# A gated transformer's last layer: the row maximum's sign is turned on ScalarE instead of VectorE

## The chip, the cores and the metric

The kernel runs on one core of a Trainium2 chip. The metric is the device time of one execution in microseconds (us), as the median of several runs. A core has five engines that run side by side, each with its own list of instructions: TensorE (PE), VectorE (DVE), ScalarE (ACT), GpSimd (POOL) and SyncE (SP). They wait for one another by semaphores: an instruction adds to a semaphore when it is done, and another waits until the count is reached.

## The reference

Two rounds of cross-attention and a feed-forward layer on `x` (4 batches, 1024 tokens, 256 columns). The change lies in the last of the four layers, the gate layer. Of the reference that layer is:

```
so = softmax(_gated_bottleneck(x2d, so_...))       # 256 gates of each token for the output columns
s_v_out, s_i_out = top_k(so, 32)
full = einsum('blc,co->blo', x, weight)
out_branch = scatter_add(zeros, s_i_out, take_along_axis(full, s_i_out) * s_v_out)
si = softmax(_gated_bottleneck(x2d, si_...))       # 256 gates of each token for the input columns
s_v_in, s_i_in = top_k(si, 32)
x_sparse = scatter_add(zeros, s_i_in, take_along_axis(x, s_i_in) * s_v_in)
in_branch = einsum('blc,co->blo', x_sparse, weight)
return out_branch + in_branch + bias
```

So each token needs two softmaxes over 256 columns (the two branches), the 32 largest of each, and two matrix products by the same weight. The kernel leaves out the indices: it keeps the exponentials of the 32 largest and zeros elsewhere, and multiplies by that.

## The kernel before

The 4096 tokens are 32 tiles of 128 rows (`TILES`). The attention layers and the first feed-forward layer come first. The gate layer begins with statistics over all tokens (`gate_norm`, `activate`) and then runs a loop over the 32 tiles, t = 0 to 31, spread over four engines, each in its own function `gate_tile(t, e)`, with e the tile's parity. It is software-pipelined: while VectorE searches tile t, the others finish tile t-1 and prepare tile t+1. No scheduler orders the work: each engine runs its list as the code writes it.

VectorE, per tile (`gate_tile`, L1289 to L1313): the logits of both branches lie in `work[e]`. Four rounds (r = 0 to 3) each find the eight largest of each branch (`max`, L1296, into `top8`) and strike them out (`match_replace`, L1300, puts -1e30 in their place; the trace shows it as two instructions, MATCH_VALUE_LOAD and MATCH_REPLACE8). After the first `match_replace` of round 0 stands the instruction of this case, L1306: it multiplies the largest value of each branch by -1 and puts it into `minus_top[e]`, which is the bias of the exponentials. At the tile's end `reciprocal` (L1310) inverts the sums of the exponentials, and the semaphore `top_ready` tells ScalarE that the 32 largest are struck out.

ScalarE, per tile (`gate_tile`, L833 to L847), in this order:

- `prepare_rows`, `prepare_acts`, `evac_hs` (L784, L789, L794) for tile t+1: copies, and the copy out of PSUM of a transpose that TensorE made (L1836)
- `rest(t-1)` (two activations at L818): exponentials of the struck-out logits into `taken`. It waits for `top_ready` of tile t-1, that is, for VectorE's end of that tile
- `scale_out(t-1)` (L824), `exponentials(t)` (L805, two of them with their sums, biased by `minus_top`), `scale_in(t-2)` (L831)
- `save_logits(t+1)` (L800), which fills the other `work` buffer, and `evac_sparse(t-1)` (L811)

GpSimd, per tile (`gate_tile`, L507): all exponentials minus those of `rest` leaves the 32 largest (L512, 128x512), times the rows (L514, `sparse`), then three additions and products into x (L505, L519, L521).

TensorE, per tile: transposes of the next rows (L1836), the logits (L1841, L1842), the full product (L1848), and for the tile before it the transposes of `sparse` (L1855) and their product (L1861).

So there are two rings. VectorE's own ring is its 17 instructions of the search. The other runs through four engines: `rest` on ScalarE (L818), L512 and L514 on GpSimd, L1855 on TensorE, L811 on ScalarE, L1861 and then L1836 on TensorE (L1836 stands behind L1861 in TensorE's list), L794 on ScalarE, and `rest` of the next tile (L818 stands behind L794 in ScalarE's list).

Of the kernel before, what the change touches and what calls it, by code (L numbers as in the profile page):

```python
# [19 lines left out]
ALU = mybir.AluOpType  # L20
ACT = mybir.ActivationFunctionType
# [19 lines left out]
FOUND = -1e30  # L41
# [35 lines left out]
def build(nc, A):  # L77

    with ExitStack() as ctx:
        def sb(name, shape, dt=F32):  # L80
            return ctx.enter_context(nc.sbuf_tensor(name, shape, dt))

        def sem(name):
            return ctx.enter_context(nc.semaphore(name))
# [51 lines left out]
        def at(first, words, pattern=None, **sizes):  # L136
            flat = arena[:, first:first + words]
            return flat.rearrange(pattern, **sizes) if pattern else flat
# [98 lines left out]
        sparse = at(3584, 256)  # L237
        sparseT = at(3840, 256, "p (k n) -> p k n", k=KH)
        in_part = [at(K16 + i * 256, 256) for i in range(2)]
        top8 = at(4608, 64, "p (r b n) -> p r b n", r=4, b=2)  # L240
        minus_top = [sb(f"minus_top{i}", [P, 2]) for i in range(2)]
        exp_sum = sb("exp_sum", [P, 2])
        inv_sum = [sb(f"inv_sum{i}", [P, 2]) for i in range(2)]
# [37 lines left out]
        top_step = sem("top_step")  # L281
# [7 lines left out]
        logitT_ps, logitT_sb, listed, diag_ready, best_ps, args_ready, exps_ready, part_ready, sum_ready, log_ready = (  # L289
            sem(n) for n in ("logitT_ps", "logitT_sb", "listed", "diag_ready", "best_ps", "args_ready", "exps_ready",  # L290
                             "part_ready", "sum_ready", "log_ready"))
# [15 lines left out]
        G = {n: sem(f"g_{n}") for n in (  # L307
            "stats rstd_ready h_ready copied bias_added hT_ps hT_sb sums_ps sums_sb bn_done bn_ready hs_ready acts_ready hsT_ps hsT_sb "
            "logit_ps full_ps work_ready minus_ready exp_ready top_ready taken_ready part_ready sparse_ready sparseT_ps "
            "sparseT_sb in_ps in_scaled part_added x_new").split()}  # L310
# [262 lines left out]
        def _(act):  # L573
# [226 lines left out]
                act.activation(work[e], mid[e][:, :], ACT.Copy).then_inc(G["work_ready"], 1)  # L800

            def exponentials(t, e):
                act.wait_ge(G["minus_ready"], t + 1)
                for br in range(2):
                    act.activation(expw[e][:, br * DIM:(br + 1) * DIM], mid[e][:, br * DIM:(br + 1) * DIM], ACT.Exp,  # L805
                                   bias=minus_top[e][:, br:br + 1], accum_out=exp_sum[:, br:br + 1]).then_inc(G["exp_ready"], 1)
# [26 lines left out]
            def gate_tile(t, e, ahead=True):  # L833
                if ahead:
                    prepare_rows(t + 1, 1 - e)
                    prepare_acts(t + 1, 1 - e)
                    evac_hs(t + 1, 1 - e)
                if not (isinstance(t, int) and t == 0):
                    rest(t - 1, 1 - e)
                    scale_out(t - 1, 1 - e)  # L840
                exponentials(t, e)
                if not isinstance(t, int) or t >= 2:
                    scale_in(t - 2, e)
                if ahead:
                    save_logits(t + 1, 1 - e)
                if not (isinstance(t, int) and t == 0):
                    evac_sparse(t - 1)  # L847
# [40 lines left out]
        def _(dve):  # L888
# [399 lines left out]

            def gate_tile(t, e):  # L1289
                dve.wait_ge(G["work_ready"], t + 1)  # L1290
                for r in range(4):
                    for br in range(2):
                        cols = work[e][:, br * DIM:(br + 1) * DIM]
                        if r:
                            dve.wait_ge(top_step, t * 16 + (4 * r + br - 1))
                        dve.max(top8[:, r, br, :], cols).then_inc(top_step, 1)  # L1296
                    for br in range(2):
                        cols = work[e][:, br * DIM:(br + 1) * DIM]
                        dve.wait_ge(top_step, t * 16 + (4 * r + br + 1))
                        dve.match_replace(cols, top8[:, r, br, :], cols, FOUND).then_inc(top_step, 1)  # L1300
                        if r == 0 and br == 0:

                            dve.wait_ge(top_step, t * 16 + 2)
                            if t >= 2:
                                dve.wait_ge(G["part_ready"], t * 3 - 3)
                            dve.tensor_scalar(minus_top[e][:, :], top8[:, 0, :, 0], -1.0, None, ALU.mult).then_inc(G["minus_ready"], 1)  # L1306
                dve.wait_ge(G["exp_ready"], t * 2 + 2)
                if t >= 2:
                    dve.wait_ge(G["in_scaled"], t - 1 + FIRST)
                step.did(dve.reciprocal(inv_sum[e][:, :], exp_sum[:, :]))  # L1310
                dve.wait_ge(top_step, t * 16 + 16)
                step.settle()
                dve.sem_inc(G["top_ready"], 1)  # L1313

            def gate_layer():
                gate_copy(0, 0)
                gate_copy(1, 1)
                with dve.Fori(1, CHUNKS // 2) as i:
                    step.enter(i - 1, 2)
                    for e in range(2):  # L1320
                        gate_copy(i * 2 + e, e)
                        group_stats(i * 2 + e - 2)
                    step.leave(CHUNKS // 2 - 1)
                group_stats(CHUNKS - 2)
                group_stats(CHUNKS - 1)
                step.settle()
                dve.bn_aggr(bn_mv[:, :], bn_parts[:, :]).then_inc(G["bn_done"], 1)

                for t in range(TILES):
                    gate_tile(t, t % 2)  # L1330
# [619 lines left out]
```

## Time and profile before

| | us |
|---|---|
| median of three runs | 803.84 (799.38 to 805.46) |
| the profiled execution, its own time | 803.86 |
| its span, first to last instruction | 802.0 |
| first `max` of the gate loop (L1296) | 570.30 |
| last `rest` of the gate loop starts (L818) | 789.45 |

Around the span lie 1.86 us that no instruction fills. All durations below are of this one execution. In a timeline row the first number is the start in us from the span's start, the second the duration in us; then come the engine, the line, the operation, out<-in, the shapes and the count, and in brackets how long the engine had been idle and what ended that. Neighbouring instructions of one engine overlap a little in such rows, so a cost is read from start to start.

### The profile page before, as it was taken

How to read it: one execution, taken by the hardware profiler on the slowest of the kernel's cores; microseconds unless marked ns; L12 is line 12 of the kernel's file. 1: busy time of each engine (PE TensorE's matmuls, PEld its weight loads, DVE VectorE, ACT ScalarE, POOL GpSimd, SP SyncE). 2: the span in 40 equal slices, each digit the busy share in tenths (PEclk: the TensorE clock that was granted, in tenths of full speed). 3: DMA queues.
4: the chain of work that ended last, by engine and by line, in shares of the span. 5: the costliest groups of instructions: out<-in, count | busy, mean ns of one | idle time of the engine just before them, and what ended most of it. 6: DMA issues, size and time to landing. Idle time of an engine off the chain costs nothing.

```text
span 802.0 us, 11535 instructions
## 1 busy us (share of the span) xinstructions
PE 620.0 (77%) x3411; PEld 342.7 (43%) x3413; DVE 532.0 (66%) x1784; ACT 411.6 (51%) x909; POOL 244.6 (31%) x362
## 2 busy tenths in 40 slices
PE   4679999998876899969899899858656676766662
PEld 3334444445443568727244443434323343433331
DVE  3444887765867642341557665654599999999993
ACT  3366667454431221343666565416765666666662
POOL 2101233113200122121112322230255555566664
PEclk9879999989967799978899999979799989899995
DMA  9660010101100012220100000000000010100101
GB/s 289 257 211 1 1 61 1 61 0 60 60 0 1 1 40 78 66 66 7 60 2 1 1 1 2 1 0 0 0 2 0 0 53 0 53 0 0 53 0 53
DMA packets 24359, 30.96 MB, mean 39 GB/s; under 512 B 1630, under 2 KB 22518, under 8 KB 24054
## 3 DMA queue, kind: packets, MB, share of 16 engines
q1 hardware_dynamic: 22660, 27.16, 10.0%
q0 software_dynamic: 768, 2.10, 0.8%
q10 hardware_dynamic: 882, 1.11, 0.5%
q8 instruction: 24, 0.39, 0.2%
q14 instruction: 25, 0.20, 0.1%
HBM read 16.71 MB, written 13.65 MB: 38 GB/s over the span
## 4 chain that ended last, share of the span: by engine, by line
PE 44%; issue 18%; DVE 14%; POOL 13%; ACT 5%; DMA 3%; POOLq 1%; SPq 0%; ACTq 0%; DVEq 0%
PE bank L1427 7%; POOL arena L512 5%; PE bank L1508 4%; PE bank L1470 4%; DVE max L924 4%; PE bank L1487 3%; PE bank L1491 3%; POOL x L505 3%; POOL arena L519 3%; PE bank L1619 3%; PE bank L1705 2%; PE bank L1630 2%; PE bank L1819 2%; PE bank L1716 2%; PE bank L1421 2%
## 5 line engine op out<-in xcount | busy, mean ns | idle before, releaser
L924 DVE TENSOR_REDUCE max<-bank 128x8 bf16<-128x512 f32 x128 | 79.4, 683 | 85.8 <-PE bank L1442 61.2
L1296 DVE MAX8 arena<-arena 128x8 f32<-128x256 f32 x256 | 95.1, 412 | 12.6 <-ACT arena L800 8.6
L1300 DVE MATCH_REPLACE8 arena<-arena 128x256 f32<-128x256 f32 x256 | 102.8, 406 | 0.0
L1427 PE MATMUL bank<-arena,kvqo 128*128 128x512 f32 x128 | 68.7, 669 | 12.3 <-ACT arena L606 12.3
L512 POOL TENSOR_TENSOR arena<-arena 128x512 f32<-128x512 f32 x32 | 40.7, 1272 | 90.8 <-ACT arena L818 90.8
L1508 PE MATMUL bank<-kvqo,arena 128*128 128x256 f32 x256 | 66.5, 390 | 2.1 <-DVE arena L934 2.1
L1861 PE MATMUL bank<-gate_all,arena 128*128 128x256 f32 x128 | 47.6, 508 | 22.5 <-ACT arena L811 22.5
L401 POOL TENSOR_SCALAR var_eps<-mean_var 128x4 f32<-128x4 f32 x16 | 4.3, 269 | 183.1 <-DVE mean_var L914 183.1
L630 ACT ACTIVATE arena<-bank 128x512 f32<-128x512 f32 x64 | 33.0, 601 | 45.3 <-PE bank L1473 36.6
L1848 PE MATMUL bank<-gate_all,arena 128*128 128x256 f32 x128 | 36.7, 410 | 24.5 <-ACT arena L824 24.0
L1470 PE MATMUL bank<-qT,k_diag 32*128 32x512 f32 x256 | 48.0, 672 | 3.4 <-DVE max L924 2.9
L1508 PEld LDWEIGHTS bank<-kvqo,arena 128*128 128x128 f32 x256 | 44.1, 192 | 13.4 <-DVE arena L934 3.0
L1848 PEld LDWEIGHTS bank<-gate_all,arena 128*128 128x128 f32 x128 | 22.7, 196 | 49.4 <-ACT arena L824 42.4
L1841 PE MATMUL bank<-gate_all,arena 128*128 128x512 f32 x64 | 40.4, 720 | 2.1 <-ACT arena L789 2.1
L1861 PEld LDWEIGHTS bank<-gate_all,arena 128*128 128x128 f32 x128 | 27.4, 236 | 33.7 <-ACT arena L811 30.4
L805 ACT ACTIVATE arena<-bank,minus_top 128x256 f32<-128x256 f32 x64 | 29.8, 470 | 23.0 <-DVE minus_top L1306 23.0
L1427 PEld LDWEIGHTS bank<-arena,kvqo 128*128 128x128 f32 x128 | 23.9, 204 | 41.0 <-issue 28.6
L630 ACT ACTIVATE big<-bank 128x512 f32<-128x512 f32 x64 | 33.0, 602 | 14.1 <-PE bank L1473 7.3
L1855 PE MATMUL bank<-consts,arena 128*128 128x128 f32 x64 | 14.5, 310 | 31.5 <-POOL arena L514 31.5
L818 ACT ACTIVATE arena<-arena,minus_top 128x256 f32<-128x256 f32 x64 | 28.9, 499 | 15.4 <-DVEq L1313 14.9
L597 ACT ACTIVATE arena<-x,shift,rstd 128x256 f32<-128x256 f32 x64 | 33.0, 586 | 6.4 <-POOL shift L406 6.4
L939 DVE TENSOR_TENSOR x<-x,bank 128x512 f32<-128x512 f32 x32 | 21.7, 683 | 18.7 <-PE bank L1510 18.6
(237 smaller groups left out, 1389.3 us busy)
## 6 DMA issues: line engine op xcount, KB each, us to landing
rows_back<-normed SPq DMA_DIRECT2D x4, 1024.0 KB, 8.6
rows_norm<-normed SPq DMA_DIRECT2D x8, 512.0 KB, 3.7
normed<-rows_back SPq DMA_DIRECT2D x4, 1024.0 KB, 5.4
out<-x SPq DMA_DIRECT2D x4, 1024.0 KB, 4.4
x<-in_x SPq DMA_DIRECT2D x1, 3072.0 KB, 21.5
heavy_w<-in_heavy_w SPq DMA_DIRECT2D x1, 2048.0 KB, 11.6
x<-in_x SPq DMA_DIRECT2D x2, 512.0 KB, 8.9
kvqo<-in_kvqo SPq DMA_DIRECT2D x2, 512.0 KB, 8.1
```

The source lines that it names most:

```text
L512: pool.tensor_tensor(taken, expw[e], taken, ALU.subtract).then_inc(G["taken_ready"], 1)
L597: ins = act.activation(h[:, t, :], x[:, a * 4 + t, :], ACT.Identity, bias=shift[:, t:t + 1], scale=rstd[:, t:t + 1])
L630: act.activation(probs[4 * m + i], quad[i][:, :], ACT.Exp, scale=SCALE).then_inc(s["s_exp"], 1)
L924: dve.tensor_reduce(max16[:, :, slot0:slot0 + 2], quad[i][:, :].rearrange("p (t h k) -> p t h k", t=CHUNK_TILES, h=2), AX_X, ALU.max).then ...
L1296: dve.max(top8[:, r, br, :], cols).then_inc(top_step, 1)
L1300: dve.match_replace(cols, top8[:, r, br, :], cols, FOUND).then_inc(top_step, 1)
L1427: mm = pe.matmul(front[m][:, :], Wq[l][:, k, m * P:(m + 1) * P], hT[:, k, :], start=(k == 0), stop=(k == KH - 1))
L1470: pe.matmul(quad[i][:, :], k_diag[rows, m, b * P:(b + 1) * P], qT[c % 2][rows, m, :], start=True, stop=False)
L1508: pe.matmul(out, yT[c % 2][:, m, t * P:(t + 1) * P], Wo[l][:, m, :], start=(i == 0 and m == 0), stop=False, skip_group_check=True)
L1841: pe.matmul(mid[e][:, :], acts[e], lin_bd[:, :], start=True, stop=False)
L1848: mm = pe.matmul(score[e][:, 0:DIM], hsT[e][:, k, :], gate_w[:, k, :], start=(k == 0), stop=(k == KH - 1))
L1861: mm = pe.matmul(out_banks[e][:, 0:DIM], sparseT[:, k, :], gate_w[:, k, :], start=(k == 0), stop=(k == KH - 1))
```

## The change

ScalarE makes `minus_top[e]` itself, by an activation of the kind Copy with scale -1, just ahead of the exponentials that use it. The `tensor_scalar` on VectorE goes. Since ScalarE now reads `top8` at a time of its own, `top8` becomes two buffers by parity, and VectorE waits, before it writes the eight largest of tile t, until ScalarE has read those of tile t-2. The wait for `part_ready`, which kept VectorE from overwriting a `minus_top` that was still in use, goes too, as ScalarE now writes and reads it in its own order.

```diff
-        top8 = at(4608, 64, "p (r b n) -> p r b n", r=4, b=2)
+        top8 = [at(4608 + 64 * i, 64, "p (r b n) -> p r b n", r=4, b=2) for i in range(2)]
...
             def exponentials(t, e):
+                act.wait_ge(top_step, t * 16 + 2)
+                act.activation(minus_top[e][:, :], top8[e][:, 0, :, 0], ACT.Copy, scale=-1.0).then_inc(G["minus_ready"], 1)
                 act.wait_ge(G["minus_ready"], t + 1)
...
             def gate_tile(t, e):
                 dve.wait_ge(G["work_ready"], t + 1)
+                if t >= 2:
+                    dve.wait_ge(G["minus_ready"], t - 1)
                 for r in range(4):
...
-                        dve.max(top8[:, r, br, :], cols).then_inc(top_step, 1)
+                        dve.max(top8[e][:, r, br, :], cols).then_inc(top_step, 1)
...
-                        dve.match_replace(cols, top8[:, r, br, :], cols, FOUND).then_inc(top_step, 1)
-                        if r == 0 and br == 0:
-
-                            dve.wait_ge(top_step, t * 16 + 2)
-                            if t >= 2:
-                                dve.wait_ge(G["part_ready"], t * 3 - 3)
-                            dve.tensor_scalar(minus_top[e][:, :], top8[:, 0, :, 0], -1.0, None, ALU.mult).then_inc(G["minus_ready"], 1)
+                        dve.match_replace(cols, top8[e][:, r, br, :], cols, FOUND).then_inc(top_step, 1)
```

On VectorE, from the end of one tile into the first two rounds of the next (a tile from t = 2 on), the list before reads as follows; `arena` is the pool of buffers that holds `work` and `top8`.

```order
L1310 RECIPROCAL inv_sum<-exp_sum 128x2 [waits g_exp_ready]
L1296 MAX arena<-arena 128x8 [waits top_step,dve_step,g_work_ready]
L1296 MAX arena<-arena 128x8
L1300 MATCH_REPLACE arena<-arena 128x256 [waits top_step]
L1306 TENSOR_SCALAR minus_top<-arena 128x2 [waits g_part_ready,top_step]
L1300 MATCH_REPLACE arena<-arena 128x256 [waits top_step]
L1296 MAX arena<-arena 128x8 [waits top_step] x2
```

The same place in the changed kernel:

```order
L1308 RECIPROCAL inv_sum<-exp_sum 128x2 [waits g_exp_ready]
L1300 MAX arena<-arena 128x8 [waits top_step,dve_step,g_minus_ready,g_work_ready]
L1300 MAX arena<-arena 128x8
L1304 MATCH_REPLACE arena<-arena 128x256 [waits top_step] x2
L1300 MAX arena<-arena 128x8 [waits top_step] x2
```

The TENSOR_SCALAR and its wait for `part_ready` are gone, the two MATCH_REPLACE stand together, and the tile's first MAX waits for `minus_ready` as well.

On ScalarE, in the loop, from the copy of the transposes to the copy of the sparse transposes, the list before:

```order
L794 ACTIVATE arena<-bank 128x256 [waits g_full_ps,g_hsT_ps]
L818 ACTIVATE arena<-arena,minus_top 128x256 [waits g_part_added,g_top_ready]
L818 ACTIVATE arena<-arena,minus_top 128x256
L824 ACTIVATE arena<-bank,inv_sum 128x256 [waits g_full_ps]
L805 ACTIVATE arena,exp_sum<-bank,minus_top 128x256 [waits g_minus_ready]
L805 ACTIVATE arena,exp_sum<-bank,minus_top 128x256
L831 ACTIVATE arena<-bank,inv_sum 128x256 [waits g_part_added,g_top_ready,g_in_ps]
L800 ACTIVATE arena<-bank 128x512 [waits g_taken_ready,g_logit_ps]
L811 ACTIVATE arena<-bank 128x256 [waits g_in_ps,g_sparseT_ps]
```

The same place in the changed kernel:

```order
L794 ACTIVATE arena<-bank 128x256 [waits g_full_ps,g_hsT_ps]
L820 ACTIVATE arena<-arena,minus_top 128x256 [waits g_part_added,g_top_ready]
L820 ACTIVATE arena<-arena,minus_top 128x256
L826 ACTIVATE arena<-bank,inv_sum 128x256 [waits g_full_ps]
L803 ISA
L804 ACTIVATE minus_top<-arena 128x2 [waits top_step]
L807 ACTIVATE arena,exp_sum<-bank,minus_top 128x256 [waits g_minus_ready]
L807 ACTIVATE arena,exp_sum<-bank,minus_top 128x256
L833 ACTIVATE arena<-bank,inv_sum 128x256 [waits g_part_added,g_top_ready,g_in_ps]
L800 ACTIVATE arena<-bank 128x512 [waits g_taken_ready,g_logit_ps]
L813 ACTIVATE arena<-bank 128x256 [waits g_in_ps,g_sparseT_ps]
```

An instruction that works out the semaphore's target (ISA) and the new activation of 128x2 stand between `scale_out` and the exponentials; the rest keeps its order. TensorE's, GpSimd's and SyncE's lists are unchanged.

## Rows read from the trace of the kernel before

**Rows 1.** The page, part 2: busy tenths of VectorE in forty slices of 20 us.

```profile
DVE  3444887765867642341557665654599999999993
```

**Rows 2.** DVE's groups by line: shapes and count, busy us, mean ns, idle before.

```profile
L1296 DVE MAX8 arena<-arena 128x8 f32<-128x256 f32 x256 | 95.1, 412 | 12.6 <-ACT arena L800 8.6
...
L1306 DVE TENSOR_SCALAR minus_top<-arena 128x2 f32<-128x2 f32 x32 | 28.2, 882 | 0.0
```

**Rows 3.** Line L1306's own view: shortest, median and longest duration in ns.

```profile
L1306 DVE TENSOR_SCALAR minus_top<-arena x32: 157/1166/1247, 571.4 to 783.4; 128x2 f32<-128x2 f32 x32
```

**Rows 4.** Timeline, L1306 and what follows it in tile 0 and tile 6.

```profile
571.35 0.16 DVE L1306 TENSOR_SCALAR minus_top<-arena 128x2 f32<-128x2 f32 x1
571.42 0.09 DVE L1300 MATCH_VALUE_LOAD arena<-arena 128x8 f32 x1
...
612.26 1.27 POOL L512 TENSOR_TENSOR arena<-arena 128x512 f32<-128x512 f32 x1 [2.77 <-ACT arena L818]
612.30 1.25 DVE L1306 TENSOR_SCALAR minus_top<-arena 128x2 f32<-128x2 f32 x1
613.46 0.08 DVE L1300 MATCH_VALUE_LOAD arena<-arena 128x8 f32 x1
```

**Rows 5.** Timeline of the ring, tile 8 on VectorE, all engines.

```profile
625.62 0.91 ACT L818 ACTIVATE arena<-arena,minus_top 128x256 f32<-128x256 f32 x2 [0.93 <-DVEq L1313]
...
627.93 0.47 ACT L805 ACTIVATE arena<-bank,minus_top 128x256 f32<-128x256 f32 x1 [1.05 <-DVE minus_top L1306]
...
629.68 0.40 ACT L811 ACTIVATE arena<-bank 128x256 f32<-128x256 f32 x1
...
632.00 0.63 PE L1836 MATMUL bank<-consts,arena 128*128 128x128 f32 x2
...
632.53 0.15 DVE L1310 RECIPROCAL inv_sum<-exp_sum 128x2 f32<-128x2 f32 x1
632.67 0.38 ACT L794 ACTIVATE arena<-bank 128x256 f32<-128x256 f32 x1 [2.09 <-PE bank L1836]
632.95 0.89 ACT L818 ACTIVATE arena<-arena,minus_top 128x256 f32<-128x256 f32 x2
```

**Rows 6.** The same for tile 9, the next one.

```profile
633.86 0.16 DVE L1306 TENSOR_SCALAR minus_top<-arena 128x2 f32<-128x2 f32 x1
633.92 1.28 POOL L512 TENSOR_TENSOR arena<-arena 128x512 f32<-128x512 f32 x1 [2.87 <-ACT arena L818]
...
636.63 0.38 ACT L811 ACTIVATE arena<-bank 128x256 f32<-128x256 f32 x1 [0.66 <-PE bank L1855]
...
637.64 0.72 POOL L521 TENSOR_TENSOR x<-x,arena 128x256 f32 x1 [0.17 <-POOL arena L519]
638.04 0.38 PE L1836 MATMUL bank<-consts,arena 128*128 128x128 f32 x2
...
638.46 0.38 ACT L794 ACTIVATE arena<-bank 128x256 f32<-128x256 f32 x1 [0.70 <-PE bank L1836]
638.65 0.15 DVE L1310 RECIPROCAL inv_sum<-exp_sum 128x2 f32<-128x2 f32 x1
```

**Rows 7.** A window of 1 us: PE, PEld, DVE, ACT, POOL busy, then granted clock.

```profile
630.00:631.00 1.00, 0.87 (x2) 0.78 (x3) 1.00 (x6) 0.58 (x3) 0.83 (x2) 0.50 0.00 0
```

**Rows 8.** Timeline of L1836: first and last of the ten slow pairs in the loop.

```profile
617.42 0.63 PE L1836 MATMUL bank<-consts,arena 128*128 128x128 f32 x2
...
761.10 0.63 PE L1836 MATMUL bank<-consts,arena 128*128 128x128 f32 x2
```

**Rows 9.** ScalarE's timeline: a small activation, and a wait for its own result.

```profile
10.00 0.20 ACT L583 ACTIVATE gates<-gates 128x4 f32<-128x4 f32 x1 [3.59 <-DMA bias_gates<-in_bias_gates]
...
163.83 0.60 ACT L637 ACTIVATE arena<-bank 128x512 f32<-128x512 f32 x1 [1.54 <-PE bank L1491]
164.46 0.63 ACT L639 ACTIVATE arena<-arena 128x512 f32<-128x512 f32 x1
```

**Rows 10.** ScalarE's last table load.

```profile
570.28 1.28 ACT L872 ACT_TABLE_LOAD   x1
```

## The prediction

> **What bounds the kernel now.** I read the page's slices first. From the slice that begins at 581 us (the thirtieth of forty) VectorE is busy nine tenths or more in all but the last [rows 1]: this is the gate loop, 32 tiles from 570.30 us to the last `rest` at 789.45 us (table above), 219.15 us, 6.85 us a tile. Then VectorE's groups by line. In the loop it does nothing but search, and of the 12.6 us that it sat idle ahead of the 256 MAX8, 8.6 us lie ahead of the very first one [rows 2]. So what counts is the time that each instruction takes on VectorE.
>
> One group stands out. L1306 turns the sign of 128x2 values, and its 32 instances hold VectorE for 28.2 us [rows 2]: the shortest takes 157 ns, the median 1166 ns [rows 3]. The timeline says why. In tile 0 the instruction takes 0.16 us and the next one starts 0.07 us after it. In tile 6 GpSimd's L512 starts at 612.26 us, L1306 at 612.30 us, and it ends at 613.55 us, with L512 (613.53 us); the next one starts 1.16 us after it [rows 4]. In tile 9 L1306 starts at 633.86 us, L512 only at 633.92 us, and L1306 is short again, 0.16 us [rows 5, 6]. So L1306 isn't slow: where L512 has begun before it, it is held until L512 ends. The two meet because both follow VectorE's end of the tile before, L512 by way of `rest` (0.98 us after it: 632.95 to 633.92 us) and L1306 by way of the first two MAX8.
>
> Next, who else could set the end. The four-engine ring (L818, L512, L514, L1855, L811, L1861, L1836, L794, L818) has a length of its own. In tile 9 `rest` starts at 632.95 us and L794 at 638.46 us; the next `rest` can follow L794 by 0.28 us (632.67 to 632.95 us), so the ring takes 5.79 us [rows 5, 6]. In tile 8 it took 7.33 us (625.62 to 632.95 us): there TensorE's granted clock was 0.50, its lower level of 1.2 GHz [rows 7], the pair at L1836 took 0.63 us rather than 0.38 us, and L811 came 4.06 us after `rest` instead of 3.68 us, because the exponentials waited for the held L1306 until 627.93 us [rows 5, 6]. Of the 30 pairs at L1836 from tile 2 on, ten took 0.63 or 0.64 us; the rows show the first and the last [rows 8]. One tile in three, then, runs its slow part at the lower clock.
>
> **The change part by part.**
>
> *The tensor_scalar goes from VectorE.* The instruction overlaps the next one by 0.09 us (0.16 less 0.07 us; 1.25 less 1.16 us [rows 4]), so 32 of them cost 28.2 - 32 x 0.09 = 25.3 us of VectorE's path. Nothing lies beside it: VectorE sets the pace. Without it a tile takes VectorE 6.05 us: from `reciprocal` to `reciprocal`, 632.53 to 638.65 us, 6.12 us with a short L1306 [rows 5, 6], less 0.07 us. Thirty-two times 6.05 is 193.6 us, and 219.15 - 25.3 is 193.9 us, so the two counts agree. Against the profiled execution this is 803.86 - 25.3 = 778.5 us. That execution is the median of the runs shown, 803.84 us, to 0.02 us.
>
> *The copy on ScalarE.* It adds an activation of 128x2, a register instruction and a wait for its own result. The nearest row is an activation of 128x4, 0.20 us; a wait for its own result shows 0.03 us between end and start (164.43 to 164.46 us) [rows 9]. I take 0.23 us. The ends are nothing and the 0.38 us of a 128x256 activation at L794 [rows 6]. It costs nothing in either case as long as ScalarE has the time: in tile 9, where the exponentials did not wait, ScalarE still stood idle 0.66 us ahead of L811, waiting for TensorE's L1855 [rows 6]. That wait covers the copy. What stands behind it on ScalarE are the exponentials, L831, L800 and L811; VectorE needs L800 and the sums only for its next tile and at its tile's end. If the cover were gone, each tenth of a microsecond would lengthen the ring by as much.
>
> *The waits.* VectorE's first MAX8 waits for ScalarE's copy of two tiles earlier, which ScalarE must have made before the exponentials whose sums VectorE has already waited for; it is never late. The wait for `part_ready` went with L1306. One wait for another: I take nothing; at the top 0.03 us, the 0.03 us of [rows 9], in 30 tiles, 0.9 us. The second buffer for `top8` moves no data.
>
> *What is late next.* VectorE's ring of 6.05 us is longer than the four-engine ring at full clock (5.79 us), and shorter than that ring at the lower clock. For the latter I take tile 8's 7.33 us less the 0.38 us that the held L1306 put into it, 6.95 us. VectorE runs one tile ahead and waits little, but the end is set by the last `rest`, so the longer ring counts. A slow tile puts `rest` 0.90 us behind, and a fast one makes good at most 0.26 us. With one slow tile in three the mean is (6.95 + 2 x 5.79)/3 = 6.18 us, 0.13 us over VectorE's pace, and over 31 tiles 3.9 us are given back. The sum: 803.86 - 25.3 + 3.9 = 782.5 us.
>
> **The rivals.**
>
> *Nothing is given back.* If the lower clock comes at most once in five tiles, the ring's mean is (6.95 + 4 x 5.79)/5 = 6.02 us, under VectorE's 6.05 us, and the time is 778.5 us. For it: the same matmuls in tiles shorter by an eighth leave TensorE idle for less. Against it: TensorE's gaps between L1848, L1855 and L1861 stay, since GpSimd and ScalarE make them. The Trainium skill says on the page "TensorE: Matmul & The Clock Gate", section "What's actually happening", that the clock follows how busy TensorE has been of late; by that rule a denser loop would be granted the full clock more often, and the result would be this one. The trace shows the fall, not yet what a denser loop would get.
>
> *The clock falls more often.* If every second tile is slow, because the timing of the falls meets the new tile length worse, the mean is (6.95 + 5.79)/2 = 6.37 us, 0.32 us over, 9.9 us given back: 788.4 us. Nothing in the trace speaks for it except that the falls are regular.
>
> *The hold moves on.* In tile 9 GpSimd's L521 ends at 638.36 us, 0.29 us ahead of `reciprocal` [rows 6]. When the ring lags by more, `reciprocal` falls into L521 (0.72 us), and if that held it as L512 held L1306, up to ten slow tiles would pay up to 0.72 us, 7.2 us at most: between 782.5 and 789.7 us, in the middle 786.1 us. The trace has no `reciprocal` beside GpSimd. Against it speaks that MAX8 and MATCH_REPLACE8 run beside GpSimd all the time and take 412 ns in the mean [rows 2]. The skill's page "SBUF — State Buffer", section "Who interferes with whom", has VectorE and GpSimd share one pair of ports that one holds for a whole instruction, and counts `tensor_scalar` among those that can want it, but not an instruction with one input outside the fast modes; by that rule `reciprocal` goes free and this rival falls.
>
> *Slower: a table load around the copy.* If Copy needed another table than the exponentials, two loads of 1.28 us [rows 10] would stand in each tile, 2.56 + 0.23 us with 0.66 us of cover: the ring would take 5.79 + 2.13 = 7.92 us against 6.85 us now, 32 x 1.07 = 34 us more, 838 us. It decides from 1.7 us of extra ScalarE work a tile (0.66 us of cover and 1.06 us to the present pace). Against it: L824 and L831 are copies among the same exponentials, and the last table load stands at 570.28 us, ahead of the loop [rows 10].
>
> *No gain.* If every tile were slow, the ring would be 6.95 us against 6.85 us, some 807 us. The two in three that are fast now speak against it.
>
> **How the numbers follow.** The forecast, 782.5 us, has 0.52; nothing given back (778.5) 0.24; more falls (788.4) 0.13; the hold moves on (786.1) 0.07; the table load (838) 0.02; no gain (807) 0.02. The runs of before lie from 0.6% under to 0.2% over their median, and about 1% is what a measurement can tell from no change. I let the range reach from 777.0 us (a little under 778.5 us for the durations read to 0.01 us, and for the runs' spread) to 789.0 us, which takes in both middle rivals and the 0.9 us of waits. Faster by over 1% (under 795.8 us) are the first four, 0.96; within 1% the last, 0.02; slower 0.02.
>
> **What would show it.** Right: no TENSOR_SCALAR in the loop; VectorE's tiles of 6.05 us; the new activation at some 0.2 us, with the exponentials about 0.8 us earlier against the tile's start where L1306 was held; ScalarE still idle ahead of L811; and in some tiles `rest` following L794 and not VectorE's end. Wrong: VectorE idle ahead of MAX8 for ScalarE, a `reciprocal` over 0.2 us, the ring at full clock longer than 6.05 us, table loads in the loop, or a last `rest` less than 18 us earlier than now.

## The result and the profile after

The changed kernel takes 780.2 us (median of four runs, 777.84 to 782.74) against 803.47 us before: a ratio of 0.971 (95% interval 0.9678 to 0.9741), 23.3 us less. Its profiled execution took 782.74 us with a span of 780.8 us; it reached the gate loop at 572.37 us (before: 570.30 us) and started the last `rest` at 768.23 us (before: 789.45 us). The loop itself went from 219.15 to 195.86 us, 23.29 us less; 2.07 us were lost ahead of it, where nothing was changed, and what follows the last `rest` takes the same, 12.57 us against 12.55 us. So the loop is the place to look at, and its length a sharper measure than the whole time.

VectorE's groups by line in the changed kernel (shapes and count, busy us and mean ns, idle us before and what ended it); L1300 is `max` now and L1304 `match_replace`:

```profile
L1304 DVE MATCH_REPLACE8 arena<-arena 128x256 f32<-128x256 f32 x256 | 102.7, 409 | 0.0
L1300 DVE MAX8 arena<-arena 128x8 f32<-128x256 f32 x256 | 95.5, 415 | 14.7 <-ACT arena L800 8.6 <-DVE inv_sum L1308 6.0
```

The tensor_scalar of [rows 2] is gone with its 28.2 us. The search itself takes what it took. New is the last figure: 6.0 us of idle time ahead of MAX8, put down to a wait for `reciprocal` (now L1308). Not all of it is a loss: the idle time ahead of MAX8 was 12.6 us before [rows 2] and is 14.7 us now, 2.1 us more; the other 4 us were there too, with no releaser named. The timeline shows where it is. The first pair is the step from tile 0 to tile 1, the second the one to tile 2, the third pair the last `reciprocal` of the loop and the last `rest` (L820 now):

```profile
578.13 0.16 DVE L1308 RECIPROCAL inv_sum<-exp_sum 128x2 f32<-128x2 f32 x1
578.42 0.75 DVE L1300 MAX8 arena<-arena 128x8 f32<-128x256 f32 x2
...
584.20 0.15 DVE L1308 RECIPROCAL inv_sum<-exp_sum 128x2 f32<-128x2 f32 x1
584.56 0.75 DVE L1300 MAX8 arena<-arena 128x8 f32<-128x256 f32 x2 [0.21 <-DVE inv_sum L1308]
...
768.00 0.16 DVE L1308 RECIPROCAL inv_sum<-exp_sum 128x2 f32<-128x2 f32 x1
768.23 0.51 ACT L820 ACTIVATE arena<-arena,minus_top 128x256 f32<-128x256 f32 x1 [1.79 <-DVEq L1311]
```

From tile 2 on, where the new wait for `minus_ready` stands, MAX8 follows `reciprocal` by 0.36 us, not 0.29 us. The 31 steps from the first `reciprocal` to the last make 189.87 us, 6.125 us a tile; the first is 6.07 us and all the others 6.12 or 6.13 us. Inside the loop VectorE waits for no other engine; the 8.6 us on ScalarE's L800 lie ahead of the first MAX8, as before. And the last `rest` starts 0.23 us behind the last `reciprocal`, so at the end the loop is VectorE's own.

The ring in tile 11, to be read beside [rows 6], with the sign copy at L804, the exponentials at L807, L813 for the former L811 and L1834 for the former L1836:

```profile
640.51 0.38 ACT L794 ACTIVATE arena<-bank 128x256 f32<-128x256 f32 x1 [1.79 <-PE bank L1834]
640.79 0.89 ACT L820 ACTIVATE arena<-arena,minus_top 128x256 f32<-128x256 f32 x2
...
641.94 0.20 ACT L804 ACTIVATE minus_top<-arena 128x2 f32<-128x2 f32 x1
642.17 0.47 ACT L807 ACTIVATE arena<-bank,minus_top 128x256 f32<-128x256 f32 x1
...
644.47 0.38 ACT L813 ACTIVATE arena<-bank 128x256 f32<-128x256 f32 x1 [0.43 <-PE bank L1853]
...
645.88 0.38 PE L1834 MATMUL bank<-consts,arena 128*128 128x128 f32 x2
...
646.30 0.38 ACT L794 ACTIVATE arena<-bank 128x256 f32<-128x256 f32 x1 [0.71 <-PE bank L1834]
```

The copy takes 0.20 us and the exponentials follow 0.23 us after its start. ScalarE still waits 0.43 us ahead of L813 (0.66 us in [rows 6]), so the copy lies in idle time. From `rest` (640.79 us) to the next possible one (646.30 + 0.28 us) the ring takes 5.79 us, to the hundredth what it took before. In this tile `rest` lagged: it came 1.45 us behind VectorE's end of tile 10 (`reciprocal` at 639.34 us), because L1834 ran at the lower clock. Such tiles are fewer than the ten of [rows 8], six of thirty pairs; the first and the last:

```profile
596.58 0.63 PE L1834 MATMUL bank<-consts,arena 128*128 128x128 f32 x2
...
749.87 0.63 PE L1834 MATMUL bank<-consts,arena 128*128 128x128 f32 x2
```

In twelve tiles `reciprocal` does fall into GpSimd's L521, and it isn't held. Here it starts 0.59 us before L521 ends and is done in 0.15 us:

```profile
669.85 0.72 POOL L521 TENSOR_TENSOR x<-x,arena 128x256 f32 x1 [0.17 <-POOL arena L519]
669.98 0.15 DVE L1308 RECIPROCAL inv_sum<-exp_sum 128x2 f32<-128x2 f32 x1
```

### The profile page after: what moved, and what is told of

Its sections match the earlier page's. It is cut to its first block, busy times and chain, and to the rows that moved or that the text cites. A ratio compares the mean times of both kernels' runs of the same rounds, so it can differ in the third digit from the quotient of the medians.

```text
span 780.8 us, 11563 instructions
## 1 busy us (share of the span) xinstructions
PE 615.8 (79%) x3411; PEld 339.7 (44%) x3413; DVE 506.7 (65%) x1752; ACT 417.1 (53%) x941; POOL 244.6 (31%) x362
## 4 chain that ended last, share of the span: by engine, by line
PE 50%; issue 16%; POOL 13%; DVE 12%; ACT 6%; POOLq 1%; DMA 1%; SPq 0%; ACTq 0%; DVEq 0%
PE bank L1425 8%; POOL arena L512 5%; PE bank L1468 5%; DVE max L926 5%; PE bank L1506 4%; PE bank L1703 4%; PE bank L1714 4%; PE bank L1485 3%; PE bank L1489 3%; POOL x L505 3%; POOL arena L519 3%; PE bank L1617 3%; PE bank L1628 2%; PE bank L1817 2%; PE bank L1419 2%
## 5 line engine op out<-in xcount | busy, mean ns | idle before, releaser
L1300 DVE MAX8 arena<-arena 128x8 f32<-128x256 f32 x256 | 95.5, 415 | 14.7 <-ACT arena L800 8.6
L1304 DVE MATCH_REPLACE8 arena<-arena 128x256 f32<-128x256 f32 x256 | 102.7, 409 | 0.0
L512 POOL TENSOR_TENSOR arena<-arena 128x512 f32<-128x512 f32 x32 | 40.6, 1270 | 67.5 <-ACT arena L820 67.5
L1859 PE MATMUL bank<-gate_all,arena 128*128 128x256 f32 x128 | 43.4, 469 | 15.2 <-ACT arena L813 15.2
L1846 PE MATMUL bank<-gate_all,arena 128*128 128x256 f32 x128 | 37.1, 414 | 17.0 <-ACT arena L826 16.7
L1839 PE MATMUL bank<-gate_all,arena 128*128 128x512 f32 x64 | 38.2, 683 | 2.1 <-ACT arena L789 2.1
L1853 PE MATMUL bank<-consts,arena 128*128 128x128 f32 x64 | 14.7, 314 | 29.3 <-POOL arena L514 29.3
L1859 PEld LDWEIGHTS bank<-gate_all,arena 128*128 128x128 f32 x128 | 25.3, 220 | 25.9 <-ACT arena L813 23.3
L692 ACT ACTIVATE arena<-bank,consts 128x256 f32<-128x256 f32 x32 | 15.0, 472 | 31.7 <-PE bank L1703 31.7
L1703 PE MATMUL bank<-arena,heavy_w 128*128 128x256 f32 x128 | 31.1, 405 | 0.7 <-ACT maxT L623 0.7
```

The lines of the kernel that those rows point to most:

```text
L512: pool.tensor_tensor(taken, expw[e], taken, ALU.subtract).then_inc(G["taken_ready"], 1)
L1300: dve.max(top8[e][:, r, br, :], cols).then_inc(top_step, 1)
L1304: dve.match_replace(cols, top8[e][:, r, br, :], cols, FOUND).then_inc(top_step, 1)
L1703: mm = pe.matmul(heavy_banks[m % 4][:, 0:ROUTED], w1h[:, k, m * P:(m + 1) * P], pickedT[b % 2][:, k, :], start=(k == 0), stop=(k == KH - 1))
L1839: pe.matmul(mid[e][:, :], acts[e], lin_bd[:, :], start=True, stop=False)
L1846: mm = pe.matmul(score[e][:, 0:DIM], hsT[e][:, k, :], gate_w[:, k, :], start=(k == 0), stop=(k == KH - 1))
```

## The experiments

Each was timed against the kernel before in three or five rounds. The tile length is that of VectorE, from the first `reciprocal` to the last over 31 steps, in one profiled execution.

| run | time, us | ratio to before (95%) | VectorE's tile, us |
|---|---|---|---|
| kernel before | 803.47 | 1 | 6.874 |
| changed kernel | 780.2 | 0.971 (0.9678 to 0.9741) | 6.125 |
| e3_early_sign | 785.19 | 0.9768 (0.9729 to 0.9807) | 6.263 |
| e6_other_op | 782.82 | 0.9718 (0.9679 to 0.9757) | 6.133 |
| e4_idle_sign | 813.43 | 1.0114 (1.0068 to 1.0159) | 7.155 |
| e1_no_wait | 778.46 | 0.9686 (0.9653 to 0.9719) | 6.057 |
| e2_one_buffer | 778.19 | 0.9694 (0.9647 to 0.974) | 6.059 |
| e8_wait_moved | 778.21 | 0.9672 (0.9631 to 0.9713) | 6.058 |
| e9_fewer_waits | 781.67 | 0.9714 (0.9673 to 0.9755) | 6.047 |
| e5_act_1 | 783.26 | 0.9742 (0.9692 to 0.9792) | 6.124 |
| e5_act_3 | 801.46 | 0.9996 (0.9955 to 1.0036) | 6.792 |
| e7_warm | 781.53 | 0.9729 (0.9683 to 0.9774) | 6.125 |

The whole times of one kernel differ by 1 to 12 us from run to run. The profiles point at the stretch ahead of the loop, where no run changed anything: the loop began anywhere from 568.78 us (e9_fewer_waits) to 577.57 us (e5_act_3). Differences of 2 us in the second column therefore say little. The last column is steadier: from tile 2 on the steps of one run agree to 0.02 us, except in the kernel before, e4_idle_sign and e5_act_3.

**Is the instruction held, and by what? (e3, e6, e4.)** The first run leaves the sign on VectorE and moves it up by one `match_replace`:

```diff
                         dve.max(top8[:, r, br, :], cols).then_inc(top_step, 1)
+                    if r == 0:
+                        dve.wait_ge(top_step, t * 16 + 2)
+                        if t >= 2:
+                            dve.wait_ge(G["part_ready"], t * 3 - 3)
+                        dve.tensor_scalar(minus_top[e][:, :], top8[:, 0, :, 0], -1.0, None, ALU.mult).then_inc(G["minus_ready"], 1)
...
-                        if r == 0 and br == 0:
-
-                            dve.wait_ge(top_step, t * 16 + 2)
-                            if t >= 2:
-                                dve.wait_ge(G["part_ready"], t * 3 - 3)
-                            dve.tensor_scalar(minus_top[e][:, :], top8[:, 0, :, 0], -1.0, None, ALU.mult).then_inc(G["minus_ready"], 1)
```

> The kernel before with the tensor_scalar still on VectorE but moved up by one match_replace, right behind the two MAX8 of round 0. Theory that L512 holds it: it now starts some 0.3 us ahead of L512, is never held (0.16 us each), costs VectorE 0.07 us a tile, and the time is 803.5 - 25.3 + 32 x 0.07 = 780.4 us. Rival that the instruction is slow in itself beside GpSimd or by its waits: it stays near 1.1 us and the time near 803 us. Rival that L512 now waits for it: L512 starts later by up to 0.1 us, hidden.

It is never held: all 32 take 0.17 us, beside an L512 of 1.27 us that starts behind them. The timeline of one tile:

```profile
626.73 0.75 DVE L1296 MAX8 arena<-arena 128x8 f32<-128x256 f32 x2
627.52 0.17 DVE L1301 TENSOR_SCALAR minus_top<-arena 128x2 f32<-128x2 f32 x1
627.59 0.08 DVE L1305 MATCH_VALUE_LOAD arena<-arena 128x8 f32 x1
627.66 1.27 POOL L512 TENSOR_TENSOR arena<-arena 128x512 f32<-128x512 f32 x1 [1.43 <-ACT arena L818]
```

The same instruction with the same waits, 0.3 us earlier, gives most of the gain with nothing on ScalarE: the loop takes 200.35 us. It costs more than was expected, though, 0.21 us a tile (6.263 less 6.057 us, the tile of e1_no_wait below, which has no tensor_scalar) and not 0.07 us. Right behind MAX8 it starts only when MAX8 has ended (627.48 us), as it needs MAX8's result; in its old place it overlapped the `match_replace` ahead of it. The 0.14 us more make 4.5 us over 32 tiles, nearly all of the 4.8 us by which the time missed 780.4 us.

The second run keeps the place and the waits and changes the operation:

```diff
-                            dve.tensor_scalar(minus_top[e][:, :], top8[:, 0, :, 0], -1.0, None, ALU.mult).then_inc(G["minus_ready"], 1)
+                            dve.tensor_reduce(minus_top[e][:, :], top8[:, 0, :, :], AX_X, ALU.max, negate=True).then_inc(G["minus_ready"], 1)
```

> The kernel before with the tensor_scalar replaced, at the same place and with the same waits, by a tensor_reduce (maximum of the eight, negated) with the same result. Theory that tensor_scalar in particular is held by L512: the tensor_reduce runs beside L512 in about 0.15 us, and the time is about 780 us. Rival that any instruction there is held, by the waits or by the place: it takes 1.1 us too, and the time is about 803 us.

In ten tiles the tensor_reduce starts inside L512, and it is done in 0.16 us each time:

```profile
659.16 1.27 POOL L512 TENSOR_TENSOR arena<-arena 128x512 f32<-128x512 f32 x1 [1.61 <-ACT arena L818]
659.21 0.16 DVE L1306 TENSOR_REDUCE minus_top<-arena 128x2 f32<-128x16 f32 x1
659.29 0.08 DVE L1300 MATCH_VALUE_LOAD arena<-arena 128x8 f32 x1
```

Neither the place nor the waits hold the instruction, then: it is the tensor_scalar itself, while L512 runs. In the kernel before it was held in 22 tiles, in each of which L512 had started 0.04 to 0.13 us ahead of it; in the nine others with an L512 that one started at most 0.01 us ahead, or later, and the tensor_scalar was short. What it wants of GpSimd no run shows; the tensor_reduce also reads another piece, 128x16 and not 128x2. The Trainium skill's page "SBUF — State Buffer", section "Who interferes with whom", says that VectorE and GpSimd share a pair of ports which one of them holds for a whole instruction, that `tensor_scalar` can want it and that `tensor_reduce` on this chip never does. The 22 held tensor_scalars and these ten tensor_reduces agree with it.

The third puts an idle tensor_scalar back into the changed kernel:

```diff
+        spare = sb("spare", [P, 2])
...
                         dve.match_replace(cols, top8[e][:, r, br, :], cols, FOUND).then_inc(top_step, 1)
+                        if r == 0 and br == 0:
+                            dve.wait_ge(top_step, t * 16 + 2)
+                            dve.tensor_scalar(spare[:, :], top8[e][:, 0, :, 0], -1.0, None, ALU.mult)
```

> The changed kernel, ScalarE still turns the sign, and VectorE does its old tensor_scalar at its old place as well, into a spare tile that nobody reads. Theory that the gain is VectorE's held instruction alone: it is held again in some 22 tiles, VectorE's path grows by about 25 us, and the time is 803 to 806 us though the exponentials start early. Rival that the gain comes from the earlier exponentials on ScalarE: the time stays at 780 to 783 us.

The gain is gone and more: 813.43 us, though the exponentials start early as in the changed kernel. The group, and one meeting with GpSimd (L513 is L512 there):

```profile
L1308 DVE TENSOR_SCALAR spare<-arena 128x2 f32<-128x2 f32 x32 | 34.9, 1090 | 0.0
```

```profile
642.51 1.27 POOL L513 TENSOR_TENSOR arena<-arena 128x512 f32<-128x512 f32 x1 [2.77 <-ACT arena L821]
642.63 1.18 DVE L1308 TENSOR_SCALAR spare<-arena 128x2 f32<-128x2 f32 x1
```

So the gain isn't the earlier exponentials. Against the changed kernel the loop grew from 195.86 to 227.88 us, by 32.0 us, and the tensor_scalar's 34.9 us less 32 overlaps of 0.09 us are 32.0 us. The expected 803 to 806 us were too low because I had 22 tiles held, as before; here 30 of 32 are, and from tile 2 on the tiles take 7.13 to 7.26 us. Before, the eight tiles that escaped from tile 2 on had a `rest` 0.35 to 0.43 us behind VectorE's end, so that L512 came too late to hold anything. In this run `rest` follows each `reciprocal` by 0.22 to 0.37 us from tile 2 on. Two things add up. The ring, no longer stretched by late exponentials, fits into these tiles even at the lower clock (6.95 us by the prediction's estimate), so `rest` lags less. And the new wait, which this run keeps, starts the tensor_scalar some 0.07 us later: in four tiles `rest` lagged by 0.36 or 0.37 us, as in tiles that escaped before, and L513 still began 0.06 to 0.08 us ahead of it. No run separates the two.

**What did the new wait cost? (e1, e2, e8, e9.)** VectorE has already waited for the sums of tile t-2 before its tile t, and ScalarE makes them behind the sign copy, so the new wait orders nothing that isn't ordered. The first run drops it:

```diff
                 dve.wait_ge(G["work_ready"], t + 1)
-                if t >= 2:
-                    dve.wait_ge(G["minus_ready"], t - 1)
                 for r in range(4):
```

> The changed kernel without VectorE's new wait for minus_ready (the wait for the sums of tile t-2 already covers it, as ScalarE makes the copy ahead of those exponentials). Theory: that wait is never late but costs VectorE some 0.07 us ahead of each tile's first MAX8 from tile 2 on (gap from reciprocal to MAX8 0.36 us in the changed kernel, 0.28 us before); without it the tile goes from 6.13 to 6.05 us and the time falls by 30 x 0.07 = 2.2 us, to some 778 us. Rival: the 0.07 us come from something else at the tile's start, or the four-engine ring sets the pace now; then the tile stays 6.13 us and the time 780 us.

The tile goes from 6.125 to 6.057 us, and MAX8 follows `reciprocal` by 0.28 us again:

```profile
612.56 0.41 DVE L1302 MATCH_REPLACE8 arena<-arena 128x256 f32<-128x256 f32 x1
612.89 0.16 DVE L1306 RECIPROCAL inv_sum<-exp_sum 128x2 f32<-128x2 f32 x1
613.17 0.75 DVE L1298 MAX8 arena<-arena 128x8 f32<-128x256 f32 x2
```

The second run drops the wait as well and also takes the second `top8` buffer away:

```diff
-        top8 = [at(4608 + 64 * i, 64, "p (r b n) -> p r b n", r=4, b=2) for i in range(2)]
+        top8 = [at(4608, 64, "p (r b n) -> p r b n", r=4, b=2) for i in range(2)]
```

> As e1_no_wait, and top8 is a single buffer again (VectorE's wait for the sums of tile t already orders ScalarE's copy ahead of VectorE's next MAX8). Theory: the second buffer does nothing for the time; same as e1_no_wait within 1 us, tile 6.05 us. Rival: with one buffer something waits for the copy; VectorE idle ahead of MAX8 and a longer tile.

Nothing changes, 6.059 us a tile: neither the wait nor the buffer was needed. The third run keeps a wait for `minus_ready` but hangs it on another instruction:

```diff
-                if t >= 2:
-                    dve.wait_ge(G["minus_ready"], t - 1)
...
                 dve.wait_ge(G["exp_ready"], t * 2 + 2)
                 if t >= 2:
                     dve.wait_ge(G["in_scaled"], t - 1 + FIRST)
+                if t >= 1:
+                    dve.wait_ge(G["minus_ready"], t)
                 step.did(dve.reciprocal(inv_sum[e][:, :], exp_sum[:, :]))
```

> As the changed kernel, but VectorE's wait for minus_ready stands ahead of the reciprocal of the tile before instead of ahead of the first MAX8 (which had three other semaphores to wait for; the reciprocal has two). Theory: the 0.07 us are the price of a fourth semaphore at one instruction's start; the tile goes back to 6.06 us, 778 us. Rival: each wait costs 0.07 us wherever it stands; the tile stays at 6.13 us, 780 us, with the gap now ahead of the reciprocal.

The wait is free there, 6.058 us a tile:

```profile
612.35 0.15 DVE L1308 RECIPROCAL inv_sum<-exp_sum 128x2 f32<-128x2 f32 x1
612.63 0.76 DVE L1298 MAX8 arena<-arena 128x8 f32<-128x256 f32 x2
```

A wait that is long fulfilled cost 0.07 us ahead of the first MAX8, where it was the fourth semaphore, and nothing ahead of `reciprocal`, where it was the third. These runs can't tell the number of semaphores from the place: `reciprocal` stands behind a `match_replace` that is still running, which may cover a wait, while MAX8 has to wait for the `reciprocal` just ahead of it. The Trainium skill's page "Perfetto Trace Analysis", section "Identifying Dependency Chains", says that an instruction with waits on several engines may get extra instructions ahead of it for them; the 0.20 us of idle time ahead of MAX8 would be such a place, but these rows don't show the extra instruction itself. The fourth run, again without the new wait, asks whether the rest of the gap can be saved as well:

```diff
                 if t >= 2:
                     dve.wait_ge(G["in_scaled"], t - 1 + FIRST)
-                step.did(dve.reciprocal(inv_sum[e][:, :], exp_sum[:, :]))
                 dve.wait_ge(top_step, t * 16 + 16)
-                step.settle()
-                dve.sem_inc(G["top_ready"], 1)
+                dve.reciprocal(inv_sum[e][:, :], exp_sum[:, :]).then_inc(G["top_ready"], 1)
```

> As e1_no_wait, and the tile's end is written with less: the reciprocal itself waits for the last match_replace and raises top_ready, so that the next tile's first MAX8 waits for work_ready alone. Theory: the gap of 0.28 us from reciprocal to MAX8 is mostly the price of those waits; against 0.15 us of wait ahead of the reciprocal at most, a tile falls from 6.06 to between 5.90 and 6.00 us, 2 to 5 us less than e1_no_wait, 773 to 777 us; below 5.8 us the four-engine ring would bound. Rival: the reciprocal's own wait for the last match_replace costs as much as was saved; 6.06 us and 778 us, or up to 6.15 us and 781 us.

The rival was right. MAX8 now follows `reciprocal` by 0.08 us, but `reciprocal` follows the last `match_replace` by 0.54 us instead of 0.33 us, as it waits for that one's result: 6.047 us a tile, 0.01 us less.

```profile
616.51 0.41 DVE L1302 MATCH_REPLACE8 arena<-arena 128x256 f32<-128x256 f32 x1
617.05 0.17 DVE L1307 RECIPROCAL inv_sum<-exp_sum 128x2 f32<-128x2 f32 x1
617.13 0.73 DVE L1298 MAX8 arena<-arena 128x8 f32<-128x256 f32 x2
```

**How much room has ScalarE? (e5_act_1, e5_act_3.)** The changed kernel with one, or three, more copies of 128x512 ahead of the sign copy (here with one; with three, `3` for `1`):

```diff
+        spare = sb("spare", [P, 1, 512])
...
                 act.wait_ge(top_step, t * 16 + 2)
+                for i in range(1):
+                    act.activation(spare[:, i, :], mid[e][:, :], ACT.Copy)
                 act.activation(minus_top[e][:, :], top8[e][:, 0, :, 0], ACT.Copy, scale=-1.0).then_inc(G["minus_ready"], 1)
```

> The changed kernel with one more copy of 128x512 on ScalarE (about 0.48 us) ahead of the sign copy. Theory: ScalarE stands idle 0.43 to 0.50 us ahead of L813, which covers it; VectorE's tile stays 6.13 us and the time 780 us, at most 1 us more. Rival that ScalarE's work is on the path: 32 x 0.48 = 15 us more, 795 us.

> The same with three such copies (1.43 us). Theory: 0.45 us are covered, the rest lengthens the four-engine ring from 5.79 to 6.77 us, over VectorE's 6.13 us; with some slow tiles the time grows by 31 x 0.64 = 20 us to 27 us, to 800 to 807 us. Rival that ScalarE has plenty of time: 780 us.

One copy leaves the tile at 6.124 us: a further 0.48 us is hidden too. Its 783.26 us (778.36 to 785.89) is within what the stretch ahead of the loop makes of it. Three copies make the ring the bound, 6.70 to 6.71 us in most tiles where 6.77 us was expected, and VectorE waits for ScalarE, first ahead of `reciprocal` and then ahead of MAX8:

```profile
644.56 0.17 DVE L1311 RECIPROCAL inv_sum<-exp_sum 128x2 f32<-128x2 f32 x1 [0.43 <-ACT arena L836]
644.98 0.76 DVE L1303 MAX8 arena<-arena 128x8 f32<-128x256 f32 x2 [0.25 <-ACT arena L801]
```

With 1.43 us of extra work the whole gain is spent (801.46 us). So the cover ends between 0.48 and 1.43 us; as the ring grew from 5.79 to 6.71 us, by 0.92 us, some 0.51 us of the 1.43 us lay in idle time.

**Does the lower clock give anything back? (e7.)** Six matmuls more per tile whose result is not used, so that TensorE has less idle time:

```diff
                 mm.then_inc(G["full_ps"], 1)
+                for i in range(6):
+                    pe.matmul(F0[:, 256:512], ones16[:, :], slots16[:, :], start=True, stop=True)
```

> The changed kernel with six more matmuls (bf16, 128x256, results unused) per tile behind L1846, in TensorE's gap ahead of L1853, so that TensorE is busier. If the lower clock gives nothing back, since VectorE catches up with it between the falls: fewer slow pairs or not, the time stays at 780 us. If it does give back, as forecast: up to 4 us less where the clock stays up. If the extra matmuls lengthen the ring in slow tiles: some us more.

Two of the windows of 31 us in the loop (length; busy us and count of PE, PEld, DVE, ACT, POOL; granted clock; DMA share, GB/s), first of this run and then of the changed kernel:

```profile
575.00:606.00 31.00, 23.30 (x106) 13.97 (x105) 29.87 (x126) 22.72 (x70) 19.14 (x23) 1.00 0.00 1
...
699.00:730.00 31.00, 23.53 (x107) 14.22 (x108) 30.00 (x127) 23.16 (x71) 20.81 (x26) 1.00 0.00 0
```

```profile
579.00:610.00 31.00, 21.84 (x77) 11.95 (x75) 29.99 (x128) 22.59 (x72) 19.11 (x23) 0.94 0.00 1
...
703.00:734.00 31.00, 22.80 (x77) 12.72 (x75) 30.00 (x128) 22.50 (x72) 20.56 (x26) 0.89 0.00 0
```

The granted clock is 1.00 in these windows, the upper level of 2.4 GHz, none of the 30 pairs at L1834 from tile 2 on took over 0.38 us, and `rest` follows `reciprocal` by 0.23 to 0.32 us in every tile. VectorE's tile is 6.125 us all the same, and the loop takes 195.86 us, as in the changed kernel. In the changed kernel the lower clock costs nothing.

## Why the prediction came out, point by point

*The held tensor_scalar, 25.3 us: right.* Without the new wait 32 tiles take 32 x 6.057 = 193.8 us, against 219.15 - 25.3 = 193.9 us. That it is held while L512 runs, and not slow, is shown by e3_early_sign (same instruction, earlier) and e6_other_op (same place, another operation). That it alone is the gain is shown by e4_idle_sign, and by e6_other_op, whose loop takes 196.21 us with the sign still on VectorE. No run moved or shortened L512 itself.

*The copy on ScalarE, 0.23 us and hidden: right.* It measured 0.20 us, with the exponentials 0.23 us after its start, and e5_act_1 shows that a further 0.48 us would have been hidden. Against the tile's first MAX8 the exponentials moved up by 1.0 us, a little more than the 0.8 us given: in tile 8, where `rest` doesn't lag, they start 1.35 us behind it (621.32 to 622.67 us), and before, where L1306 was held in tile 8, 2.34 us (625.59 to 627.93 us).

*The waits, taken at nothing and 0.9 us at the top: wrong.* The wait was never late, as said, and still cost 0.068 us in each of 30 tiles, 2.0 us. I had asked only whether a wait is fulfilled in time and had bounded its price by a row of ScalarE; what counted was where it stands on VectorE: it cost 0.068 us ahead of MAX8 and nothing ahead of `reciprocal` (e8_wait_moved). Why, by the number of semaphores or by the place, stays open.

*The give-back, 3.9 us: wrong; it was nothing.* The ring's length was right (5.79 us at full clock; the six slow tiles took 6.70 to 7.27 us from `rest` to `rest`, 6.99 us in the mean, where I had 6.95 us). What failed is the number of slow tiles: six pairs of thirty ran at the lower clock, not one in three. By the prediction's own formula one slow tile in five gives a mean of 6.02 us, less than VectorE's pace: the first rival, which had 0.24. VectorE's longer tile helped, as at 6.125 us the ring makes good 0.34 us in a fast tile; but with ten slow tiles the mean of 6.18 us would still have lain above it, and with six, next to nothing was given back at 6.06 us either (the last `rest` comes 0.23 us behind VectorE in e1_no_wait, 0.61 us in e2_one_buffer). In the changed kernel `rest` lagged by up to 1.45 us on the way and caught up each time, and e7_warm shows that nothing was left to win there.

The Trainium skill's page "TensorE: Matmul & The Clock Gate", section "What's actually happening", ties the clock to how busy TensorE has been. That the denser loop fell less often, and that the one with e7_warm's extra matmuls didn't fall at all in these 30 pairs, agrees with it. The length of the tile alone doesn't decide it, though: e5_act_3, with tiles of 6.79 us, had four slow pairs. Why six and not ten stays open.

*The sum.* With what was measured it is -25.3 + 2.0 + 0 = -23.3 us, and the loop became 23.29 us shorter. The forecast had -25.3 + 0 + 3.9 = -21.4 us. The total landed close because the two wrong terms had opposite errors, 2.0 us too little and 3.9 us too much, and that is luck. So is it that the profiled execution, at 782.74 us, came within 0.3 us of the 782.5 us: the 2.07 us that it lost ahead of the loop made up the rest.

*The other rivals.* `reciprocal` fell into L521 and took 0.15 or 0.16 us, so the hold did not move on. No table was loaded in the loop. From the loop's first MAX8 on, VectorE never waited for ScalarE.

A version without the wait (e1_no_wait) does better than the changed kernel in the one measure that is fixed well enough, 6.057 against 6.125 us a tile, and with e2_one_buffer it needs no second buffer. In whole time its 778.46 us against 780.2 us can't be told apart, as the two intervals overlap.

## What to carry to other kernels

An instruction of a few elements whose duration varies by a factor of eight may be waiting for something that its semaphores don't show; look at what the other engines run at that moment and whether both end together. Before moving such a step to another engine, try it a few tenths of a microsecond earlier or as another operation: both gave most of this gain without a new handover. A wait that is always fulfilled can still cost time: drop it when an earlier wait already orders the two, or try it at another instruction.

## What the runs showed of the hardware that was not expected

- A fulfilled wait cost 0.07 us as the fourth semaphore of a MAX8 right behind a `reciprocal`, and nothing as the third of that `reciprocal`, behind a running `match_replace` (tiles of 6.125 and 6.058 us).
- A tensor_scalar that needs the result of the MAX8 just ahead of it cost 0.21 us a tile instead of the 0.07 us that it costs behind one more instruction (e3_early_sign).
- A tensor_scalar of 128x2 beside GpSimd's tensor_tensor was held for up to 1.25 us, while `tensor_reduce`, `reciprocal`, MAX8 and MATCH_REPLACE8 ran beside GpSimd at their usual lengths (0.16, 0.15, 0.41 and 0.41 us).
